# Attention to the keys: products that read PSUM, a node's own key taken off by TensorE, scores divided by counts

## The diff under test

The drains into `kl` go. TensorE opens each bank with two products of a negative identity (`minus`) and the pass's own keys, so that own key and own count are off when the bank is full. The five products read the bank in PSUM, one after the other into five buffers, and the five sums follow; the scores are then multiplied by `span` over the count. TensorE is let into a bank by the product that has read it. The reciprocal and the factor of the counts stand between products. The weights that TensorE loads from `cT` become 125 columns wide in place of 128, and `cT` is no longer cleared. The exponentials move from the 18th to the 13th copy, and the value products get five buffers too.

```diff
-    EXP_AT = 18
-    LINKS = 6
+    EXP_AT = 13
+    LINKS = 8
...
-        pr = sb("pr", [P, 2, H * H * DH], F32)
+        minus = sb("minus", [P, P], F16)
+        pr = sb("pr", [P, 5, H * H * DH], F32)
...
-                                pe.wait_ge(drained, 5 * c + t + 1)
+                                if not first:
+                                    pe.wait_ge(mult, 10 * c + t - 9)
+                                for p in range(2):
+                                    pe.matmul(K.ps[0:P, j, 0:W], minus[:], parts[:, bass.ds(5 * c + j, 1), p, 0:W]
+                                              .rearrange("p a f -> p (a f)"), start=(p == 0), stop=False)
                             for b in range(5):
                                 for p in range(2):
-                                    ins = pe.matmul(K.ps[:, j, 0:W], cT[0:P, t % 5, b], parts[:, 5 * g + b, p],
-                                                    start=(g == 0 and b == 0 and p == 0),
+                                    ins = pe.matmul(K.ps[0:P, j, 0:W], cT[0:P, t % 5, b, 0:P], parts[:, 5 * g + b, p],
+                                                    start=False,
...
-                v.memset(cT[:], 0.0).then_inc(cleared, 1)
-                v.sem_inc(drained, 5)
-                v.sem_inc(red, 2)
+                v.tensor_scalar(minus[:], K.ident16[0:P, 0:P], -1.0, None, ALU.mult).then_inc(cleared, 1)
+                v.sem_inc(red, 5)
...
                     v.wait_ge(used, 25 * c + 30)
+                    link(v.tensor_scalar(cnt[:], K.ps[0:P, 0:5, D], 1.0, None, ALU.max))
                     for b in range(5):
-                        v.tensor_scalar(cnt[:, b:b + 1], K.ps[0:P, b, D:W], -1.0, 1.0, ALU.add, ALU.max)
-                        v.scalar_tensor_tensor(kl[:, b], K.ps[0:P, b, 0:D], span,
-                                               qkv[:, bass.ds(5 * c + b, 1), D:2 * D].rearrange("p a f -> p (a f)"),
-                                               ALU.mult, ALU.subtract).then_inc(drained, 1)
-                    v.wait_ge(drained, 5 * c + 10)
-                    link(v.reciprocal(cnt[:], cnt[:]))
-                    link(v.tensor_tensor(kl[:], kl[:], cnt[:].unsqueeze(2).to_broadcast([P, 5, D]), ALU.mult))
-                    for b in range(6):
-                        if b < 5:
-
-                            v.wait_ge(red, 10 * c + b + 1)
-                            v.tensor_tensor(pr[:, b % 2].rearrange("p (h g d) -> p h g d", h=H, g=H),
...
+                        v.wait_ge(red, 10 * c + b + 1)
+                        v.tensor_tensor(pr[:, b].rearrange("p (h g d) -> p h g d", h=H, g=H),
+                                        heads(0, b).unsqueeze(2).to_broadcast([P, H, H, DH]),
+                                        K.ps[0:P, b, 0:D].rearrange("p (g d) -> p g d", g=H).unsqueeze(1)
+                                        .to_broadcast([P, H, H, DH]), ALU.mult).then_inc(mult, 1)
+                        if b == 1:
+                            link(v.reciprocal(cnt[:], cnt[:]))
+                        if b == 3:
+                            link(v.tensor_scalar(cnt[:], cnt[:], span, None, ALU.mult))
+                    for b in range(5):
+                        v.wait_ge(mult, 10 * c + b + 1)
+                        v.tensor_reduce(s[:, b], pr[:, b].rearrange("p (h g d) -> p h g d", h=H, g=H),
+                                        AX.X, ALU.add).then_inc(red, 1)
+                    v.wait_ge(red, 10 * c + 10)
+                    s5 = s[:].rearrange("p b h g -> p b (h g)")
+                    link(v.tensor_tensor(s5, s5, cnt[:].unsqueeze(2).to_broadcast([P, 5, H * H]), ALU.mult))
                     link(v.tensor_reduce(m[:], s[:], AX.X, ALU.max))
...
                         if b < 5:
-                            v.wait_ge(red, 10 * c + b + 6)
-                            v.tensor_tensor(pr[:, b % 2].rearrange("p (h d g) -> p h d g", h=H, d=DH),
+                            v.tensor_tensor(pr[:, b].rearrange("p (h d g) -> p h d g", h=H, d=DH),
...
```

More of the change, by code:

```diff
@@ L1569, in attend_to_keys @@
         cnt = sb("cnt", [P, 5], F32)
-        kl = sb("kl", [P, 5, D], F32)
-        pr = sb("pr", [P, 2, H * H * DH], F32)
+        minus = sb("minus", [P, P], F16)
+        pr = sb("pr", [P, 5, H * H * DH], F32)
         s = sb("s", [P, 5, H, H], F32)
         m = sb("m", [P, 5, H], F32)
-        (turned, moved, used, drained, cleared, own, mult, red, centred, exped, turns) = (S(tag + "_" + n) for n in (
-            "turned", "moved", "used", "drained", "cleared", "own", "mult", "red", "centred", "exped", "turns"))
+        (turned, moved, used, cleared, own, mult, red, centred, exped, turns) = (S(tag + "_" + n) for n in (
+            "turned", "moved", "used", "cleared", "own", "mult", "red", "centred", "exped", "turns"))
         made, taken, unit = (S(tag + "_" + n) for n in ("made", "taken", "unit"))
@@ L1714, in _ @@
-                    v.wait_ge(red, 10 * c + 5 + 2)
+                        v.wait_ge(red, 10 * c + b + 1)
[3 more added lines that the diff above has]
+                                        .to_broadcast([P, H, H, DH]), ALU.mult).then_inc(mult, 1)
@@ L1732, in _ @@
                             v.tensor_reduce(att[:, bass.ds(5 * c + b - 1, 1)].rearrange("p a (h d) -> p (a h) d", h=H),
-                                            pr[:, (b - 1) % 2].rearrange("p (h d g) -> p h d g", h=H, d=DH),
+                                            pr[:, b - 1].rearrange("p (h d g) -> p h d g", h=H, d=DH),
                                             AX.X, ALU.add).then_inc(red, 1)
```

## What the kernel has to compute

```python
q = (x @ wq + bq).reshape(n, H, D)      # n = 3125, H = 8, D = 16
k = (x @ wk + bk).reshape(n, H, D)
v = (x @ wv + bv).reshape(n, H, D)
score = jnp.einsum('ehd,egd->ehg', q[A], k[B])
ssum = jax.ops.segment_sum(score, A, num_segments=n)
cnt = jax.ops.segment_sum(jnp.ones((A.shape[0],), score.dtype), A, num_segments=n)
score = ssum / jnp.maximum(cnt, 1.0)[:, None, None]
score = jax.nn.softmax(score, axis=-1)
out = jnp.einsum('ehg,egd->ehd', score, v).reshape(n, EMB)
...
```

## Baseline

| what | value |
|---|---|
| time, median of 3 (lowest to highest) | 2545.51 us (2541.6 to 2546.17) |
| the profiled execution, its time and its span | 2553.13 us, 2551.3 us |
| busy, whole program: TensorE, VectorE, ScalarE | 2136.5, 2075.0, 1777.5 us |
| first drain (L1695) of the first and of the last pass | 2295.7 and about 2420 us |
| 2327 to 2358 us: TensorE, VectorE, ScalarE busy, granted clock | 24.27, 28.31, 18.66 us, 0.89 |
| scaling of 125x320 scores on VectorE (L1721), mean | 493 ns |
| reciprocal of five counts (L1700), mean | 190 ns |

### One profiled run, no edit

One profiled execution on the slowest core, in us unless ns is written; L12 is line 12 of the kernel. 1 busy time (PEld: TensorE's weight loads), 2 busy tenths in 40 slices (PEclk: granted clock), 3 DMA queues, 4 the chain that ended last, 5 costly groups with the idle time before them and its releaser, 6 DMA issues. The chain is left out here.

```text
span 2551.3 us, 89583 instructions
## 1 busy us (share of the span) xinstructions
PE 2136.5 (84%) x34184; PEld 1883.2 (74%) x34184; DVE 2075.0 (81%) x4498; ACT 1777.5 (70%) x3000; POOL 88.5 (3%) x138
## 2 busy tenths in 40 slices
PE   3799999799799799596967899879998899877746
PEld 3555555599699699495957889779997898867724
DVE  6799999788788787616169999899999999959953
ACT  5799999766666666202048999799997999746522
POOL 2211111000000000000000000000000000000000
PEclk8899999999899899798988999999999999988868
DMA  4244555543243342182812333123322333034200
GB/s 107 103 206 206 212 212 212 213 131 116 85 136 103 103 131 90 65 258 65 258 65 72 103 91 97 55 88 110 110 82 59 102 99 93 27 119 140 64 0 25
DMA packets 178872, 294.13 MB, mean 115 GB/s; under 512 B 6383, under 2 KB 158834, under 8 KB 178590
## 3 DMA queue, kind: packets, MB, share of 16 engines
q1 hardware_dynamic: 177802, 288.86, 34.2%
q0 software_dynamic: 800, 1.26, 0.2%
HBM read 205.62 MB, written 84.47 MB: 114 GB/s over the span
## 5 line engine op out<-in xcount | busy, mean ns | idle before, releaser
L1175 ACT ACTIVATE relmsk<-relad,relthr 125x625 bf16 (+1 forms) x1080 | 770.8, 811 | 19.4 <-DVE relsel L1232 18.8
L1382 PE MATMUL ps<-relmv,relsel 125*128 125x66 f16 x15000 | 734.9, 196 | 34.2 <-DVE relsel L1232 28.8
L1382 PEld LDWEIGHTS ps<-relmv,relsel 125*128 125x128 f16 x15000 | 683.5, 100 | 52.3 <-DVE relsel L1232 31.0
L1386 PE MATMUL ps<-relmv,relct 125*128 125x132 f16 x3750 | 543.2, 229 | 1.7 <-issue 1.7
L1232 DVE TENSOR_TENSOR relsel<-relmsk,relct 125x1920 f16<-125x1920 bf16 (+1 forms) x375 | 422.7, 1127 | 12.4 <-ACT relmsk L1175 12.4
L1227 DVE SCALAR_TENSOR_TENSOR relsel<-relad,relthr,relct 125x625 f16<-125x625 f16 (+1 forms) x420 | 357.6, 860 | 7.9 <-DVE relnum L1261 4.7
L453 ACT ACTIVATE stage<-ps 125x375 f32 x625 | 313.8, 602 | 37.6 <-PE ps L393 33.4
L346 DVE TENSOR_SCALAR col<-iota_col,window_col 125x376 bf16<-125x376 f16 x1250 | 308.4, 316 | 15.4 <-PE ps L393 15.4
L393 PE MATMUL ps<-col,lo 125*125 125x375 bf16 x1250 | 290.2, 345 | 16.4 <-DVE col L346 16.2
L1386 PEld LDWEIGHTS ps<-relmv,relct 125*128 125x128 f16 x3750 | 246.1, 99 | 1.9 <-issue 1.8
L393 PEld LDWEIGHTS ps<-col,lo 125*125 125x125 bf16 x1250 | 136.8, 139 | 143.4 <-DVE col L346 140.6
(11 more groups left out here) (476 smaller groups left out, 2792.1 us busy)
## 6 DMA issues: line engine op xcount, KB each, us to landing
counts<-stage SPq DMA_DIRECT2D x75, 800.0 KB, 4.8
ct<-counts_all SPq DMA_DIRECT2D x75, 800.0 KB, 4.7
relct<-counts SPq DMA_DIRECT2D x75, 800.0 KB, 4.8
counts_all<-total SPq DMA_DIRECT2D x25, 800.0 KB, 7.3
stage<-counts_all SPq DMA_DIRECT2D x25, 800.0 KB, 4.5
g1ct<-counts_all SPq DMA_DIRECT2D x25, 800.0 KB, 4.6
g2ct<-counts_all SPq DMA_DIRECT2D x25, 800.0 KB, 4.6
relad<-ad_rows SPq DMA_DIRECT2D x12, 1250.0 KB
```

The lines of the kernel that those rows point to most:

```text
L1175: act.activation(msk[:, s % 5, n, :, 0:P], ad[:, bass.ds(g % 2, 1), h] .rearrange("p a (b d) -> p (a b) d", d=PAD)[:, :, 0:P], ACT.Relu, b ...
L1382: pe.matmul(K.ps[:, b, 2 * h * F:2 * (h + 1) * F], sel[:, s % 5, h, b], vs[:, (h * 2 + p) * 2 * F:(h * 2 + p + 1) * 2 * F], start=False, s ...
L1386: ins = pe.matmul(K.ps[:, b, 0:2 * HF].rearrange("p (h a f) -> p h a f", h=H, a=2)[:, :, 1], ct[0:P, s // 5, b, s % 5], vs[:, (4 + p) * HF ...
```

## Expected

VectorE was taken to bound the kernel where the change acts. A pass falling about 3.0 us, to 28, gives 15 us over five passes; against it the first pass pays about 2 us. Expected 2534 us, range 2526 to 2548.

## Measured

The edit hardly moved the run time (-0.44%).

The changed kernel takes 2533.68 us (median of 6, 2530.21 to 2540.16) against 2545.03 us (median of 6 of the kernel before, 2541.6 to 2559.67): a ratio of 0.9956, 95% interval 0.9935 to 0.9978. The forecast was 2534 us.

What follows compares the result with a forecast made beforehand.

Steps and rivals of the forecast that it cites:

- the main path: In the loop's passes: shortening VectorE's chain shortens the pass by about 3.0 us, to 28, until TensorE's slack is used up.
- TensorE's slack: TensorE waits at most 6.9 us a pass for VectorE's drains; after load, extra work and later start it stays positive.
- Drains off: Head of the pass: 3.01 us of drains, reciprocal and key scaling go, one 0.2 us count operation stays; 2.8 us saved.
- Two count operations and the scaling: Added on VectorE: reciprocal and factor between products, about 0.4 us with their waits, and scaling of the scores, 0.5 us.
- the term for the drains: VectorE, per pass: 2.8 us saved at the head, against about 0.4 us for count operations and 0.5 us for scaling.
- Five buffers: Products in either half: start 1.34 us after the sum ahead falls to 1.14, three times per half, 1.2 us saved.
- The moved exponentials: Exponentials' new place among the copies: may cost some tenths of a us.
- TensorE, priced at 2 to 3 us a pass: TensorE's loads and ten more multiplications cost 2 to 3 us a pass in all, beside a start about 1 us later.
- Loads of 125 columns hide: TensorE's weight loads take 135 ns against 104 ns with 128 columns; most of that should hide behind the multiplications.
- The forecast's way to a slower kernel: No load's 31 ns hides: 8 us a pass, TensorE bounds at about 32 us, near 2556 us; slower by over 0.2%, 0.12.
- The first pass: The loop's first pass, which TensorE sets, is the only one to pay openly, about 2 us.

## Afterwards

### Why the prediction was right, and where its steps missed

The time came out as forecast, 2533.68 against 2534 us, and the main path was right: VectorE's chain of dependent operations sets a pass of this stage before and after, and TensorE's slack held. A pass is one of the loop's five rounds; the stage lasts from TensorE's first query, key and value product to the first copy of the next stage. The main cause is that VectorE's chain, with the wait for the exponentials at its least, 0.54 us, fell from 30.40 to 27.74 us a pass. More than half of that, 1.47 us, is five product buffers in place of two, which rid the products of waiting for the sum just ahead: with the drains kept, five buffers and the exponentials behind the 16th copy the pass took 28.93 us. The other 1.19 us is the missing drains, less the operations that came in their place. Five times 2.66 us, 1.07 us less waiting for exponentials beyond 0.54 us (1.55 us in all before, 0.48 after), and 1.02 us more ahead of the first pass, which TensorE sets, make 13.3 us; the stage in the traces fell by 13.43 us, from 199.71 to 186.28, and the medians of the timed runs by 11.35 us.

That the number fits so closely is partly luck. Over five passes taking off the drains brought some 3.6 us less than forecast; buffers, exponentials and the first pass together came out some 3.4 us better, and the misses nearly cancelled.

Point by point:

- Drains off, 2.8 us at the head: 2.58 us measured, the head being 0.43 us and not 0.2, since the first product waits for the count operation to end.
- Two count operations and the scaling, priced at 0.4 and 0.5 us: 0.90 and 0.52 us measured. Each count operation pushes the next product out by 0.43 or 0.47 us, of which 0.24 us is a wait for its own end; two such steps are twice the price. So the term for the drains, forecast as 1.9 us net, was mis-sized; it is 1.2 us.
- Five buffers, forecast as 1.2 us from six starts of 0.2 us: 1.47 us measured. Each of the six products now starts 1.13 us behind the start of the sum ahead of it, in place of 1.34 to 1.36 us, and the idle time ahead of the first value product fell from 0.24 to about 0.15 us.
- The moved exponentials, forecast as a cost of some tenths: this step was wrong in its sign and in its weight. Against the kernel before, the waits for them fell by 1.07 us, and without the move there is no gain: with the exponentials put back behind the 18th copy VectorE waited 4.07 to 5.37 us for them, and four passes took 126.78 us in place of 111.44, against 123.24 before. The reason is that ScalarE's copies follow TensorE, which follows the first product. In the second pass of that kernel the scores were ready 14.28 us after its start in place of 16.13, but ScalarE's first copy came at 4.11 us in place of 2.37, and the exponentials began at 19.16 us in place of 16.82.
- TensorE, priced at 2 to 3 us a pass beside a start 1 us later: it starts 1.35 us later (1.81 us into the second pass in place of 0.46) and turns to the next pass 1.28 us later (25.06 in place of 23.78). In this pass the granted clock was better, 0.94 in place of 0.88. In the third pass of the changed kernel, also at 0.88, TensorE needed 24.33 us from its start to that turn, where the kernel before needed 23.32: the load and the ten more multiplications cost about 1 us, half of the price or less.
- Loads of 125 columns hide: a group of fifteen multiplications takes 0.87 us before and after, while the mean load grew from 104 to 144 ns. The forecast's way to a slower kernel, loads that do not hide, did not open. The Trainium skill, in "TensorE: Matmul & The Clock Gate", section "Weight-path perf modes", says that the fast load needs 128 weights and a type other than FP32; this trace agrees, with 104 ns at 128 columns and 144 at 125. The Trainium skill, in "TensorE: Matmul & The Clock Gate", section "Back-to-back issue gap", has load and multiplication set the spacing together; here the slower load did not change it.
- The first pass, forecast as 2 us longer: 1.02 us, the stretch ahead of it having grown from 44.58 to 45.60 us, with the same granted clock of 0.88 behind the first products.

Adding the parts as if each stood alone was sound only because all of them were there. Without the drains but with two buffers, alternating products and sums and the exponentials behind the 10th copy, the stage fell by 2.26 us only, since VectorE let TensorE into the fifth bank 10.94 us into the pass, and TensorE turned to the next pass only 0.29 us ahead of VectorE. Without the drains and with five buffers, but products and sums alternating, the mean pass was no shorter (29.01 us) than with five buffers and the drains (28.95 us); half of its passes ran at a lower clock, for a reason that stays open. Not tried was the changed kernel with its count operations moved out of the products' way; whether the 0.9 us can be had stays open. Nor was `cT` left uncleared by itself; that work lies ahead of the loop, in the stretch that grew by 1.02 us.

### What to carry to other kernels

In a chain on one engine, an operation that waits for the one just ahead of it costs a start-to-start gap more; another buffer that lets it wait for an older one takes that away without taking away any operation, and here it was worth more than the operations removed. When one engine's part is shortened, work of another engine that was placed by counting that part's steps has to be placed anew, or the gain turns into a wait for it, as here with the exponentials left behind the 18th copy (31.70 us a pass, in place of 27.86). A buffer that another engine waits for is better read early and in one go, even where the order makes little difference to the engine that reads it: alternating products and sums made the mean pass 29.01 us here.

### What the runs showed of the hardware

A VectorE operation on 1024 elements began 1.13 us after the one before it when it waited for an older one, and 1.34 to 1.36 us after when it waited for the one just ahead, 0.21 to 0.23 us more; reading one operand from PSUM did not lengthen it (1221 against 1226 ns). The Trainium skill, in "VectorE: DVE Perf Modes", section "Rules for kernel authors", advises to "Minimize op *count*, not sems". Here the measurement differs: with the same operations, the wait for the exponentials at 0.54 us in both, and only buffers and waits changed, a pass became 1.47 us shorter.

TensorE's granted clock can differ from pass to pass of one loop. In the changed kernel with products and sums alternating and the exponentials behind the 10th copy, passes at 1.00 took 28.0 us and passes at 0.89 took 30.0 us, with the same work. In the slower ones some groups stood at the lower level of the clock, 1.2 in place of 2.4 GHz, with ten multiplications in 1.29 us in place of 0.76, behind waits for the banks of 0.44 to 1.00 us. The faster passes have like waits (0.55 and 1.00 us in the third), so why they alternate stays open. TensorE's part ended the passes there, and the lower clock cost 2 us. With five products in front it cost less: the third pass, at 0.88, took 28.22 us beside 27.74 us for the others.
